# First stage of a two-layer decoder: group mask as its own load, fills on GpSimd, inverse by Ln and Exp, products regrouped

## The chip, the cores and the metric

The kernel runs on all eight cores of one Trainium2 chip. Each core takes one of eight batch elements, and no core talks to another. The metric is the device time of the slowest core, in microseconds (us). Of several runs the median is given: 107.03 us for the kernel before (3 runs, 106.53 to 107.17).

## The reference

Each batch element is a matrix x of 128 tokens by 128 features, with a context of 120 rows. Two layers follow each other; each adds a self-attention, a cross-attention to the context and a feed-forward part to x. The change is in the first of the six parts, a linear attention with 16 heads of 8 features:

```python
h = layernorm(x)
Q = elu(h @ Wq.T + bq) + 1
K = elu(h @ Wk.T + bk) + 1
V = h @ Wv.T + bv
KV = einsum('bthd,bthe->bhde', K, V)
Z = 1.0 / (einsum('bthd,bhd->bth', Q, K.sum(axis=1)) + 1e-06)
out = einsum('bthd,bhde->bthe', Q, KV) * Z[..., None]
x = x + out.reshape(b, t, DIM) @ Wo.T + bo
```

The second part is a cross-attention with 16 heads of 64. Its keys and values come from the layer-normed context and from the layer-normed x together, and a mask row says which context rows count. After it come a mixture of experts, a retention, a second cross-attention and a ternary feed-forward.

## The kernel before, in words

Everything fits on the chip at once: x is one 128 x 128 tile, every weight is loaded once, and no loop runs over tiles. The five engines (TensorE, VectorE, ScalarE, GpSimd, SyncE) each have an instruction list written out by hand. An engine works through its list in order; semaphores join the lists (`wait_ge` waits, `then_inc` signals). So an instruction that waits holds up all that stand behind it on its engine.

SyncE starts most loads in one queue: x, the context, the bias row, the mask row (twice), then the second part of `lin` (signal `block_in`: the group mask `block`, the output weight `wo`, `experts`), then the weights of the later parts. ScalarE starts three loads ahead of its own work: the constants, the first part of `lin` (`lin_in`: wk, wq, wv) and the context key weights (`k0_in`).

The first stage on TensorE, in order:

- products of a tile of ones into a spare bank (`keep_warm`, `psum<-warm_b`), which nobody reads, between the real ones;
- the transposition of xn, the normed x (L358), then the one-row products that lay the biases bk and bv into the banks (L342: one row of ones times the bias row);
- the products k, q and v (L346), and the transposition of the normed context (L383);
- kv, the product of K and V with a column of ones beside V (`psum<-v,k_f`), and the residual x laid into bank 0 (L338);
- the one-row product of the bias bo, and one that turns the mask row into a column (`psum<-ones_b,mrow`);
- the denominator (`la_den`, L346 `psum<-q_f,kv_b`) and the numerator (`la_num`);
- the first half of the context keys (`psum<-c0T,xat_sb`), then the output projection (L346 `psum<-lin_sb,o_T`), the second half, the first half of the context values (`psum<-xat_sb,c0T`), the transposition for the cross-attention, the second half of the values;
- the queries and keys of the cross-attention (`psum<-hT,xat_sb`), and then the first guard product (L471, from the mask row), with which the softmax of the cross-attention begins.

A 32-bit product runs as two instructions, which the rows count apart ("halves" below).

VectorE makes the statistics of x (L774, L779), then fills of zeros and constants (L813 `mrow`, L815 `p_c`, L816 `ak_r`), then xn (L818), for which it needs the reciprocal root of the variance from GpSimd (L1324). Then come the context's statistics, hT (the copy of the transposed xn), and the two elu functions, with the exponentials from ScalarE, which give k_f and q_f. L848 and L769 multiply kv by the group mask into kv_b. Then two reciprocals over half of the columns each (L854) and two products (L769 `o_T`) make the attention's output.

Of the kernel before, what the change touches and what calls it, by code (L numbers as in the profile page):

```python
# [32 lines left out]
ACT = mybir.ActivationFunctionType  # L33
# [3 lines left out]
S, D = 128, 128  # L37
S2 = 120
# [21 lines left out]
def columns(*names):  # L60
# [33 lines left out]
    "x_in", "con_in", "lin_in", "bias_in", "block_in", "ctx_in", "mask_in", "rows_in",  # L94
# [11 lines left out]
    "warm_ok", "ones_ok", "sel_ok", "mask_row", "mask_col", "mask_zero", "mask_ok",  # L106

    "la_k", "la_q", "la_v", "la_kneg", "la_kexp", "la_qneg", "la_qexp", "la_kf", "la_qf", "la_vf", "la_kvsum",
    "la_sums", "la_kvm", "la_den", "la_num", "la_o", "la_out",
# [18 lines left out]
def build_program():  # L128
# [13 lines left out]
    with ctx:  # L142
# [151 lines left out]
        def _(sp):  # L294
# [12 lines left out]
            piece(lin, lin_d, LIN, "block", "experts", "block_in")  # L307
# [15 lines left out]
        def _(pe):  # L323
# [60 lines left out]
            keep_warm(BANK + 2 * S, 6)  # L384
# [9 lines left out]
            lay_bias(bank(0, D), "bo", start=False)  # L394
            pe.wait_ge(s["mask_row"], 2)
            one(bank(5, 1, slice(0, S2)), mrow[0:1, :], ones_b[0:1, 0:1]).then_inc(s["mask_col"], 1)
# [7 lines left out]
            def context_keys(g):  # L404
                for i in range(4):
                    last = one(bank(5 + g)[:, i * S2:(i + 1) * S2], part(xat0, XAT0, "k", (4 * g + i) * 128, 128), c0T[:])
                last.then_inc(s["cx_k0"], 1)
# [5 lines left out]
            pe.wait_ge(s["mask_ok"], 1)  # L413
            pe.wait_ge(s["k0_in"], 16)
            context_keys(0)
            pe.wait_ge(s["block_in"], 16)
            pe.wait_ge(s["la_o"], 2)
            add_to(bank(0, D), o_T[:], part(lin, LIN, "wo")).then_inc(s["la_out"], 1)
            context_keys(1)
            pe.wait_ge(s["v0_in"], 16)  # L420
            context_values(0, 7)
            turn_h(XATT0, 3)
# [332 lines left out]
        def _(dve):  # L755
# [52 lines left out]
            V.memset(v_1[:, D:D + 1], 1.0).then_inc(s["ones_ok"], 1)  # L808

# [3 lines left out]
            V.memset(mrow[:], 0.0).then_inc(s["mask_zero"], 1)  # L813
            for i in range(2):
                V.memset(p_c[i][96:128, :], 0.0).then_inc(s["at_zero"], 1)  # L815
            V.tensor_copy(ak_r[:, :, KEYS:], wide(ones_f[:, 0:PADDED - KEYS], PAIRS[0]))  # L816
# [29 lines left out]
            dve.wait_ge(s["block_in"], 16)  # L846
# [3 lines left out]
            dve.wait_ge(s["la_den"], 1)  # L850

            half = [slice(i * S // 2, (i + 1) * S // 2) for i in range(2)]
            for h in half:
                V.reciprocal(den[:, h], bank(1, 2 * S)[:, S:][:, h]).then_inc(s["v_link"], 1)  # L854
                links[0] += 1
            dve.wait_ge(s["la_num"], 1)
            for i, h in enumerate(half):
# [626 lines left out]
```

## Time and profile before

| what | value |
|---|---|
| median of 3 runs | 107.03 us (106.53 to 107.17) |
| the profiled execution, its own time | 107.12 us |
| its longest span (core 3), first to last instruction | 105.6 us |
| spans of cores 0 to 7 | 105.2, 103.5, 103.2, 105.6, 104.0, 104.6, 103.2, 103.6 us |
| mean granted clock of cores 0 to 7 | 0.999, 0.984, 0.993, 1.000, 0.967, 0.967, 0.998, 0.981 |
| TensorE busy on core 3 | 97.6 us, 92% of the span |
| VectorE, ScalarE, GpSimd busy on core 3 | 56.9, 51.1, 19.9 us |
| share of the chain that ended last on TensorE | 76% |

The profile is one execution. The span of a core runs from its first to its last instruction; the time of the execution is somewhat longer. A row of the timeline gives the start, the time taken, the engine, the source line, the operation, output<-inputs, partitions x elements, how many instructions are merged into it, and in brackets how long the engine stood idle before it and what ended that. "PE" is TensorE. The clock column (PEclk) is the share of TensorE's full clock that was granted.

### The profile page before, as it was taken

How to read it: one execution, taken by the hardware profiler on the slowest of the kernel's cores; microseconds unless marked ns; L12 is line 12 of the kernel's file. 1: busy time of each engine (PE TensorE's matmuls, PEld its weight loads, DVE VectorE, ACT ScalarE, POOL GpSimd, SP SyncE). 2: the span in 40 equal slices, each digit the busy share in tenths (PEclk: the TensorE clock that was granted, in tenths of full speed). 3: DMA queues.
4: the chain of work that ended last, by engine and by line, in shares of the span. 5: the costliest groups of instructions: out<-in, count | busy, mean ns of one | idle time of the engine just before them, and what ended most of it. 6: DMA issues, size and time to landing. Idle time of an engine off the chain costs nothing.

```text
span 105.6 us, 2282 instructions; the slowest of 8 cores (103.2 to 105.6 us)
## 1 busy us (share of the span) xinstructions
PE 97.6 (92%) x729; PEld 72.6 (69%) x729; DVE 56.9 (54%) x172; ACT 51.1 (48%) x110; POOL 19.9 (19%) x29
## 2 busy tenths in 40 slices
PE   4969999999999999998999999998999998989990
PEld 1357897787677777748998955985944775664570
DVE  3575352178858574625969752771464496043331
ACT  0504125954694557776775000389810454672080
POOL 0222002820252600269000021000402101302000
PEclk9999999999999999999999999999999999999999
DMA  1999999999999820000000000000000000000000
GB/s 37 128 248 199 254 394 381 328 306 318 317 350 346 323 106 0 0 6 0 0 3 0 6 0 0 0 0 0 0 6 3 0 0 0 6 6 0 0 0 25
DMA packets 2457, 10.81 MB, mean 102 GB/s; under 512 B 276, under 2 KB 1037, under 8 KB 1805
## 3 DMA queue, kind: packets, MB, share of 16 engines
q1 hardware_dynamic: 2013, 9.85, 29.2%
q10 hardware_dynamic: 432, 0.81, 4.1%
q8 instruction: 6, 0.10, 0.4%
q14 instruction: 6, 0.05, 0.1%
HBM read 10.60 MB, written 0.07 MB: 101 GB/s over the span
## 4 chain that ended last, share of the span: by engine, by line
PE 76%; DVE 8%; issue 5%; ACT 4%; DMA 2%; POOLq 1%; DVEq 0%; ACTq 0%
PE psum L328 41%; PE psum L547 5%; PE psum L506 3%; PE psum L492 3%; PE psum L640 3%; PE psum L556 3%; PE psum L346 3%; PE psum L524 3%; DMA x_sb<-x 2%; DVE nmax L897 2%; PE psum L495 2%; PE psum L342 2%; PE psum L707 2%; PE psum L352 1%; PE psum L358 1%
## 5 line engine op out<-in xcount | busy, mean ns | idle before, releaser
L328 PE MATMUL psum<-warm_b 128*128 128x512 bf16 (+1 forms) x71 | 19.4, 408 | 1.7 <-DVE warm_b L794 1.5
L328 PEld LDWEIGHTS psum<-warm_b 128*128 128x128 bf16 x71 | 7.1, 105 | 8.9 <-issue 4.5
L1324 POOL TENSOR_TENSOR rstd<-ag,half_n 128x1 f32<-128x1 f32 x6 | 3.2, 541 | 36.0 <-DVE ag L779 31.8
L1123 ACT ACT_TABLE_LOAD x6 | 7.7, 1283 | 2.6 <-DVE v L808 2.5
L328 PE MATMUL psum<-hT,moe_sb 128*128 128x128 f32 (+1 forms) x68 | 8.4, 278 | 0.0
L1363 POOL TENSOR_TENSOR p_s<-p_c,p_l 128x512 f32<-128x512 f32 x4 | 5.1, 1276 | 16.2 <-ACT p_l L1212 13.9
L328 PEld LDWEIGHTS psum<-hT,moe_sb 128*128 128x128 f32 (+1 forms) x68 | 7.8, 189 | 0.1
L769 DVE TENSOR_TENSOR o_t<-psum,inverse 128x128 f32<-128x128 f32 x12 | 3.0, 287 | 9.0 <-ACT inverse L1224 7.9
L897 DVE TENSOR_REDUCE nmax<-psum 128x4 f32<-128x992 f32 x6 | 7.1, 1186 | 0.5 <-PE psum L475 0.5
L769 DVE TENSOR_TENSOR arena<-psum,rows_sb 128x512 f32<-128x512 f32 (+1 forms) x8 | 4.5, 558 | 4.6 <-PE psum L328 4.5
L328 PEld LDWEIGHTS psum<-hT,xat_sb 128*128 128x128 f32 x48 | 5.5, 192 | 1.2 <-issue 1.2
L1294 ACT ACTIVATE arena<-psum 64x512 f32<-64x512 f32 x2 | 1.2, 594 | 10.5 <-PE psum L328 10.5
L1340 POOL TENSOR_TENSOR wv_lo<-xat_sb,wv_hi 128x512 fp32r<-128x512 f32 x3 | 3.8, 1270 | 12.6 <-ACT wv_hi L1159 12.6
L328 PE MATMUL psum<-hT,xat_sb 128*128 128x128 f32 x48 | 5.8, 278 | 0.0
L328 PEld LDWEIGHTS psum<-hT,ret_sb 128*128 128x128 f32 x48 | 5.4, 192 | 0.6 <-issue 0.6
L328 PE MATMUL psum<-hT,ret_sb 128*128 128x128 f32 x48 | 5.6, 276 | 0.1
L492 PE MATMUL psum<-aq,ak 64*120 64x128 f32 x48 | 5.2, 289 | 0.4 <-DVE nmax L897 0.4
L547 PE MATMUL psum<-p_c,v_c 120*64 120x128 f32 x48 | 5.0, 281 | 0.6 <-DVE o_t L769 0.4
L492 PEld LDWEIGHTS psum<-aq,ak 64*120 64x120 f32 x48 | 3.6, 179 | 2.3 <-issue 2.3
L1273 ACT ACTIVATE arena<-psum,con_sb 128x128 f32<-128x128 f32 x16 | 4.5, 362 | 1.2 <-PE psum L328 1.2
L967 DVE SCALAR_TENSOR_TENSOR arena<-psum,con_sb,arena 128x128 f32<-128x128 f32 x16 | 4.8, 342 | 0.6 <-ACT arena L1273 0.6
L495 PE MATMUL psum<-aq,ak 64*128 64x128 f32 x48 | 4.8, 272 | 0.0
(228 smaller groups left out, 203.4 us busy)
## 6 DMA issues: line engine op xcount, KB each, us to landing
ret_sb<-ret SPq DMA_DIRECT2D x1, 2048.0 KB, 27.5
xat_sb<-xat SPq DMA_DIRECT2D x3, 512.0 KB, 10.2
xat_sb<-xat SPq DMA_DIRECT2D x1, 1280.0 KB, 13.6
down_sb<-down SPq DMA_DIRECT2D x1, 1152.0 KB, 22.7
moe_sb<-moe SPq DMA_DIRECT2D x1, 1104.0 KB, 16.2
moe_sb<-moe SPq DMA_DIRECT2D x1, 1024.0 KB, 19.4
rows_sb<-rows SPq DMA_DIRECT2D x1, 632.0 KB, 11.1
xat_sb<-xat ACTq DMA_DIRECT2D x1, 512.0 KB, 7.4
```

The costliest lines, as they stand in the source:

```text
L328: return mm(out, w, m, start=True, stop=True)
L492: mm(bank(b + h, rows=slice(0, S2))[:, i * S:(i + 1) * S], ak[half, p, 0:S2], aq[half, p, :], start=(i == 0), stop=False, skip_group_check ...
L495: mm(bank(b + h)[:, (2 + i) * S:(3 + i) * S], ak[half, p, S2:KEYS], aq[half, p, :], start=False, stop=False, skip_group_check=True)
L547: last = mm(weighed_in(a, u, i)[half, :], v[a][:, 4 * u + 2 * i + h, :], p[u % 2][0:rows_, at:at + S], start=((i == 0 or u == units - 1) a ...
L769: return V.tensor_tensor(out, a, b, ALU.mult)
L897: V.tensor_reduce(out, src, AX_X, ALU.max, negate=True).then_inc(s["at_max"], 1)
L967: V.scalar_tensor_tensor(out=out, in0=up, scalar=b, in1=g, op0=ALU.add, op1=ALU.mult)\
L1123: A(warm[:, at:at + 1], ones_f[0:1, 0:1], func)
L1273: A(si[:, j, i * S:(i + 1) * S], bank(1 + j % 2)[:, i * S:(i + 1) * S], ACT.Silu, bias=vec("bg", 4 * j + i)).then_inc(s["mo_silu"], 1)
L1324: P.tensor_tensor(rstd[:, 0:1], ag[:, 1:2], half_n[:], ALU.pow).then_inc(s["ln_rstd"], 1)
L1340: P.tensor_tensor(wv_lo[:, at], part(tile, table, "v", i * BANK, BANK), wv_hi[:, at].bitcast(F32), ALU.subtract).then_inc(s["wv_lo"], 1)
L1363: P.tensor_tensor(p_s[:], p_c[u % 2][:], p_l[u % 2][:], ALU.add).then_inc(s["at_added"], 1)
```

## The change

Six edits, all in the first stage:

1. The group mask `block` (64 KB) is loaded by ScalarE's queue between the first part of `lin` and the context key weights, with a signal of its own (`groups_in`). SyncE's load of the second part of `lin` keeps `wo` and `experts`.
2. The zero fills of `p_c` and `mrow` move from VectorE to the head of GpSimd's list. The constant columns of `ak_r` stay on VectorE but stand ahead of the wait for x.
3. Another 512 keep-warm columns stand between the context's transposition and kv.
4. Behind the residual product, 512 keep-warm columns take the place of the bias bo and of the mask column; these two stand behind the numerator now, the mask column in bank 3 instead of 5.
5. The inverse of the denominator is Ln and then Exp with a scale of -1 on ScalarE, over all 128 columns, and one product on VectorE makes `o_T`.
6. Only the first two of eight context keys stand ahead of the output projection, instead of four; the wait for the mask column moves from the head of the context keys to the transposition for the cross-attention.

TensorE around kv: L383 is the context's transposition, `warm_b` the tile of ones, `v,k_f` kv, `x_sb` the residual, `bias_sb` the bias bo, `mrow` the mask column and `q_f,kv_b` first the denominator.

```order
 L383 MATMUL psum<-con_sb,cn 128x120
-L328 MATMUL psum<-warm_b 128x512
+L328 MATMUL psum<-warm_b 128x512 x2
 L328 MATMUL psum<-warm_b 128x256
 L328 MATMUL psum<-v,k_f 128x129
 L338 MATMUL psum<-x_sb,con_sb 128x128
-L342 MATMUL psum<-bias_sb,ones_f 128x128
-L328 MATMUL psum<-ones_b,mrow 120x1
+L328 MATMUL psum<-warm_b 128x512
 L346 MATMUL psum<-q_f,kv_b 128x128
```

Two products of 512 columns come in, one ahead of kv and one ahead of the denominator, and the two one-row products go out from there.

TensorE behind the denominator: the first row is the numerator, `c0T,xat_sb` the context keys, `lin_sb,o_T` the output projection.

```order
 L328 MATMUL psum<-q_f,kv_b 128x128
-L328 MATMUL psum<-c0T,xat_sb 128x120 x4
+L328 MATMUL psum<-ones_b,mrow 120x1
+L342 MATMUL psum<-bias_sb,ones_f 128x128
+L328 MATMUL psum<-c0T,xat_sb 128x120 x2
 L346 MATMUL psum<-lin_sb,o_T 128x128
-L328 MATMUL psum<-c0T,xat_sb 128x120 x4
+L328 MATMUL psum<-c0T,xat_sb 128x120 x6
```

The one-row products stand between numerator and keys now, and two of the keys have gone behind the projection.

GpSimd at its start: `p_c` and `mrow` are the fills, `rstd<-ag,half_n` is the reciprocal root that xn needs.

```order
 L129 MEMSET const-uint8-127 128x1
-L1317 UNCONDITIONAL_BRANCH
-L1324 TENSOR_TENSOR rstd<-ag,half_n 128x1
-L1346 TENSOR_TENSOR crstd<-crstd,half_n 120x1
-L1351 TENSOR_SCALAR mrow<-mrow 1x120 x2
```

```order
+L1315 UNCONDITIONAL_BRANCH
+L1342 MEMSET p_c 32x512 x2
+L1344 MEMSET mrow 128x120
+L1322 TENSOR_TENSOR rstd<-ag,half_n 128x1
+L1348 TENSOR_TENSOR crstd<-crstd,half_n 120x1
+L1353 TENSOR_SCALAR mrow<-mrow 1x120 x2
```

Three fills now stand ahead of the first root; the rest of GpSimd's list keeps its order.

The diff, without the two lists of signal names, which gain `groups_in`, `zero_ok`, `la_log` and `la_inv`:

```diff
-            piece(lin, lin_d, LIN, "block", "experts", "block_in")
+            piece(lin, lin_d, LIN, "wo", "experts", "block_in")
...
             tr(bank(4, S2), cn[:], ident[0:S2, 0:S2]).then_inc(s["cx_turned"], 1)
-            keep_warm(BANK + 2 * S, 6)
+            keep_warm(2 * BANK + 2 * S, 6)
...
             lay(bank(0, D), x[:])
-            lay_bias(bank(0, D), "bo", start=False)
-            pe.wait_ge(s["mask_row"], 2)
-            one(bank(5, 1, slice(0, S2)), mrow[0:1, :], ones_b[0:1, 0:1]).then_inc(s["mask_col"], 1)
+            keep_warm(BANK, 6)
...
             one(bank(2, S), kv_b[:, 0:D], q_f[:]).then_inc(s["la_num"], 1)
 
-            def context_keys(g):
-                for i in range(4):
+            pe.wait_ge(s["mask_row"], 2)
+            one(bank(3, 1, slice(0, S2)), mrow[0:1, :], ones_b[0:1, 0:1]).then_inc(s["mask_col"], 1)
+            lay_bias(bank(0, D), "bo", start=False)
+
+            def context_keys(g, some=range(4)):
+                for i in some:
                     last = one(bank(5 + g)[:, i * S2:(i + 1) * S2], part(xat0, XAT0, "k", (4 * g + i) * 128, 128), c0T[:])
-                last.then_inc(s["cx_k0"], 1)
+                    if i == 3:
+                        last.then_inc(s["cx_k0"], 1)
...
             pe.wait_ge(s["cx_gain"], 1)
-            pe.wait_ge(s["mask_ok"], 1)
             pe.wait_ge(s["k0_in"], 16)
-            context_keys(0)
+            context_keys(0, (0, 1))
             pe.wait_ge(s["block_in"], 16)
-            pe.wait_ge(s["la_o"], 2)
+            pe.wait_ge(s["la_o"], 1)
             add_to(bank(0, D), o_T[:], part(lin, LIN, "wo")).then_inc(s["la_out"], 1)
+            context_keys(0, (2, 3))
             context_keys(1)
             pe.wait_ge(s["v0_in"], 16)
             context_values(0, 7)
+            pe.wait_ge(s["mask_ok"], 1)
             turn_h(XATT0, 3)
...
+            V.tensor_copy(ak_r[:, :, KEYS:], wide(ones_f[:, 0:PADDED - KEYS], PAIRS[0]))
 
 
             dve.wait_ge(s["x_in"], 16)
             statistics(x[:]).then_inc(s["ln_var"], 1)
-            V.memset(mrow[:], 0.0).then_inc(s["mask_zero"], 1)
-            for i in range(2):
-                V.memset(p_c[i][96:128, :], 0.0).then_inc(s["at_zero"], 1)
-            V.tensor_copy(ak_r[:, :, KEYS:], wide(ones_f[:, 0:PADDED - KEYS], PAIRS[0]))
             dve.wait_ge(s["ln_rstd"], LINEAR + 1)
...
-            dve.wait_ge(s["block_in"], 16)
+            dve.wait_ge(s["groups_in"], 16)
             dve.wait_ge(s["la_kvsum"], 1)
...
-            dve.wait_ge(s["la_den"], 1)
-
-            half = [slice(i * S // 2, (i + 1) * S // 2) for i in range(2)]
-            for h in half:
-                V.reciprocal(den[:, h], bank(1, 2 * S)[:, S:][:, h]).then_inc(s["v_link"], 1)
-                links[0] += 1
             dve.wait_ge(s["la_num"], 1)
-            for i, h in enumerate(half):
-                dve.wait_ge(s["v_link"], links[0] - 1 + i)
-                mul(o_T[:, h], bank(2, S)[:, h], den[:, h]).then_inc(s["la_o"], 1)
-
+            dve.wait_ge(s["la_inv"], 1)
+            mul(o_T[:], bank(2, S), den[:]).then_inc(s["la_o"], 1)
...
             for tile, src, (lo, hi), done in ((lin, lin_d, (LIN["wk"][0], sum(LIN["wv"])), "lin_in"),
+                                              (lin, lin_d, (LIN["block"][0], sum(LIN["block"])), "groups_in"),
                                               (xat0, xat0_d, (XAT0["k"][0], sum(XAT0["k"])), "k0_in")):
...
             context_gain(0)
+            act.wait_ge(s["la_den"], 1)
+            A(den[:], bank(1, 2 * S)[:, S:], ACT.Ln).then_inc(s["la_log"], 1)
+            act.wait_ge(s["la_log"], 1)
+            A(den[:], den[:], ACT.Exp, scale=-1.0).then_inc(s["la_inv"], 1)
             act.wait_ge(s["mask_col"], 1)
-            A(mcol[:], bank(5, 1, slice(0, S2)), ACT.Copy).then_inc(s["mask_ok"], 1)
+            A(mcol[:], bank(3, 1, slice(0, S2)), ACT.Copy).then_inc(s["mask_ok"], 1)
             context_gain(1)
...
+            for i in range(2):
+                P.memset(p_c[i][96:128, :], 0.0).then_inc(s["at_zero"], 1)
+            pool.wait_ge(s["at_zero"], 2)
+            P.memset(mrow[:], 0.0).then_inc(s["mask_zero"], 1)
             pool.wait_ge(s["ones_ok"], 1)
             root(LINEAR)
```

## Rows read from the trace of the kernel before

**Rows 1.** Stretches of core 3: limits, length, busy time by engine (instructions), clock, DMA.

```profile
10.23:22.85 12.62, 12.62 (x66) 10.76 (x67) 4.76 (x14) 6.58 (x16) 3.45 (x4) 1.00 1.00 328
22.85:105.60 82.75, 77.17 (x639) 57.48 (x638) 46.54 (x123) 41.98 (x90) 14.55 (x17) 1.00 0.18 61
```

**Rows 2.** Stretches of core 6, kv to the guard product and from there on.

```profile
9.83:20.49 10.66, 10.09 (x66) 8.11 (x68) 4.76 (x14) 6.70 (x16) 3.46 (x4) 1.00 1.03 332
20.49:103.20 82.71, 77.16 (x639) 57.47 (x638) 46.56 (x123) 41.98 (x90) 14.56 (x17) 1.00 0.20 68
```

**Rows 3.** Timeline of TensorE on core 3.

```profile
6.55 1.22 PE L342 MATMUL psum<-bias_sb,ones_f 1*128 1x128 f32 x4
...
9.37 0.85 PE L328 MATMUL psum<-warm_b 128*128 128x512 bf16 x2
...
10.79 0.64 PE L338 MATMUL psum<-x_sb,con_sb 128*128 128x128 f32 x2
11.36 0.79 PE L342 MATMUL psum<-bias_sb,ones_f 1*128 1x128 f32 x2
...
13.10 1.90 PE L328 MATMUL psum<-c0T,xat_sb 128*128 128x120 f32 x8
...
16.93 1.29 PE L328 MATMUL psum<-xat_sb,c0T 128*120 128x512 f32 x2
...
18.17 1.02 PE L328 MATMUL psum<-xat_sb,c0T 128*120 128x512 f32 x2
```

**Rows 4.** Timeline of TensorE on core 6.

```profile
10.40 0.43 PE L338 MATMUL psum<-x_sb,con_sb 128*128 128x128 f32 x2
10.76 0.48 PE L342 MATMUL psum<-bias_sb,ones_f 1*128 1x128 f32 x2
...
11.18 0.49 PE L346 MATMUL psum<-q_f,kv_b 128*128 128x128 f32 x2
...
11.77 1.12 PE L328 MATMUL psum<-c0T,xat_sb 128*128 128x120 f32 x8
13.22 0.46 PE L346 MATMUL psum<-lin_sb,o_T 128*128 128x128 f32 x2 [0.32 <-DVE o_T L769]
...
15.67 0.30 PE L358 MATMUL psum<-con_sb,xn 128*128 128x128 f32 x1 [0.25 <-DVE xn L790]
```

**Rows 5.** Timeline of TensorE on core 5, kv.

```profile
9.70 0.77 PE L328 MATMUL psum<-v,k_f 128*128 128x129 f32 x2 [0.72 <-DVE k_f L841]
```

**Rows 6.** Stretches of core 5: kv to the guard product, and 12 to 15 us.

```profile
9.70:21.81 12.11, 12.11 (x66) 10.38 (x67) 4.75 (x14) 6.49 (x15) 3.70 (x5) 0.74 0.99 308
12.00:15.00 3.00, 3.00 (x16) 3.00 (x16) 1.27 (x4) 0.67 (x2) 0.00 (x0) 0.50 0.96 284
```

**Rows 7.** Timeline of GpSimd (POOL) and VectorE (DVE) on core 3.

```profile
4.37 0.54 POOL L1324 TENSOR_TENSOR rstd<-ag,half_n 128x1 f32<-128x1 f32 x1 [3.68 <-DVE ag L779]
...
4.52 1.02 DVE L815 MEMSET p_c<- 32x512 f32 x2 [0.16 <-issue]
...
5.69 0.34 DVE L818 TENSOR_SCALAR xn<-x_sb,ag,rstd 128x128 f32<-128x128 f32 x1
...
12.99 0.97 DVE L854 RECIPROCAL den<-psum 128x64 f32<-128x64 f32 x2 [1.39 <-PE psum L346]
...
13.88 0.41 DVE L769 TENSOR_TENSOR o_T<-psum,den 128x64 f32<-128x64 f32 x2
```

**Rows 8.** The page's costliest groups, GpSimd: busy us, mean ns, idle before.

```profile
L1363 POOL TENSOR_TENSOR p_s<-p_c,p_l 128x512 f32<-128x512 f32 x4 | 5.1, 1276 | 16.2 <-ACT p_l L1212 13.9
```

**Rows 9.** Line L1220 on core 3: shortest, median and longest duration in ns.

```profile
L1220 ACT ACTIVATE ln_sum<-psum x6: 384/384/386, 30.9 to 93.2; 128x256 f32<-128x256 f32 x6
```

**Rows 10.** Timeline of ScalarE (ACT) and VectorE on core 3, an exponential and its reader.

```profile
9.02 0.31 ACT L1133 ACTIVATE k_n<-k_n 128x128 f32<-128x128 f32 x1 [5.00 <-DVE k_n L834]
...
9.43 0.23 DVE L839 TENSOR_SCALAR k_n<-k_n 128x128 f32<-128x128 f32 x1
```

**Rows 11.** Timeline of VectorE on core 2, the first product with the group mask.

```profile
10.78 0.29 DVE L848 TENSOR_SCALAR kv_b<-lin_sb,psum 128x128 f32<-128x128 f32 x1 [1.34 <-DMA lin_sb<-lin]
```

More of the change, by code:

```diff
@@ L92 @@
 SIGNALS = (
-    "x_in", "con_in", "lin_in", "bias_in", "block_in", "ctx_in", "mask_in", "rows_in",
+    "x_in", "con_in", "lin_in", "bias_in", "groups_in", "block_in", "ctx_in", "mask_in", "rows_in",
     "k0_in", "q0_in", "v0_in", "o0_in", "moe_in", "up_in", "down_in", "xat1_in", "ret_in", "ffn_in", "out_done",
@@ L104 @@
     "cx_k1_out", "cx_k1_cos", "cx_k1_sin", "cx_k1_ok", "cx_k1_r", "cx_v1", "cx_v1_out",
-    "warm_ok", "ones_ok", "sel_ok", "mask_row", "mask_col", "mask_zero", "mask_ok",
+    "warm_ok", "ones_ok", "zero_ok", "sel_ok", "mask_row", "mask_col", "mask_zero", "mask_ok",
     "la_k", "la_q", "la_v", "la_kneg", "la_kexp", "la_qneg", "la_qexp", "la_kf", "la_qf", "la_vf", "la_kvsum",
-    "la_sums", "la_kvm", "la_den", "la_num", "la_o", "la_out",
+    "la_sums", "la_kvm", "la_den", "la_log", "la_inv", "la_num", "la_o", "la_out",
     "at_q", "at_k", "at_q_r", "at_k_r", "at_q_out", "at_k_out",
```

## Prediction

> **What bounds the kernel now.** I read the cores first, then the stretch of each up to the first guard product, then TensorE's rows in it. All eight cores run the same program, yet they span 103.2 to 105.6 us. The profiled execution took 107.12 us, 1.52 more than its longest span and 0.09 above the median of 107.03; the sums below are made against 107.12.
>
> Where do the cores part? From the first guard product (L471) to the last instruction, core 3, the slowest, takes 82.75 us and core 6, one of the fastest, 82.71 [rows 1, 2]. So the difference lies before that product, which starts at 22.85 on core 3 and at 20.49 on core 6, and the kernel's time is that start on the slowest core + 82.75 + 1.52. The change moves no instruction behind it.
>
> From the product of keys and values (kv below, `psum<-v,k_f`) to the guard, core 3 needs 12.62 us and core 6 10.66 for the same instructions [rows 1, 2]. On core 3 TensorE is busy for 12.62 of the 12.62: no wait for another engine is left. What differs is the level of its clock. Eight halves of context keys take 1.90 us on core 3 and 1.12 on core 6 [rows 3, 4]. The clock column reads 1.00 on core 3 all the while [rows 1], though these durations are those of the lower of its two levels, 1.2 of 2.4 GHz; on core 5 the column does read 0.50 for that level, between 12 and 15 us [rows 6]. By durations core 6 rose at about 10.5, inside the residual product at 10.40 (0.43 us, where core 3 took 0.64), and core 3 only inside the context values at 16.93 (1.29 us, the next such pair 1.02), at about 17.5 [rows 3, 4].
>
> What did the engine do before? Core 3 ran one-row bias products, four halves from 6.55 and two from 11.36 [rows 3]. Core 6 rose after a stretch of full products. Core 5 had stood 0.72 us waiting for k_f before kv, and from kv on (0.77 us for that pair) it shows the low level [rows 5, 6]. So one-row products and that wait stand where the level is lost or not reached, and the slow cores set the time.
>
> **The change part by part**, on core 3 unless said otherwise.
>
> *Zero fills to GpSimd.* The reciprocal root on GpSimd is done at 4.37 + 0.54 = 4.91, but xn starts at 5.69, because VectorE still works on the fills of p_c (4.52, 1.02 us) and the constant keys [rows 7]. Without them xn starts at about 5.0: -0.69. GpSimd's own price has no row: at least nothing that matters, at most two of its 512-wide additions, 2 x 1.28 [rows 8], which from about 1.1 us end at 3.7, with the mask row near 4.0 and so before the 4.37 at which the root begins. No cost either way here; where x lands earlier, each us beyond the root's start would delay it by as much. What is late next is the load of the bias row, for which the products behind the transposition wait and whose landing has no row, and hT, which stands behind the context's statistics on VectorE. So between 0 and 0.69 comes back; with nothing nearer I take the middle, -0.35.
>
> *512 more keep-warm columns before kv.* At the low level they cost 512 / 1.2 GHz = 0.43. The present 768 columns, from 9.37, last 0.64, to 10.01, and kv starts at 10.23 [rows 1, 3]: 0.22 of it fills a wait. +0.21 on the path. On core 5 all of it goes into the 0.72 wait [rows 5]: nothing there.
>
> *Bias and mask products behind the numerator, 512 keep-warm columns in their place.* On core 6 these stand from 10.76 to the denominator at 11.18, 0.42 us [rows 4]; the columns cost 0.21 at the high level: -0.21, as kv_b is ready by then. The moved ones run while the inverse is made, and half of the context keys (1.12 / 2 = 0.56) go behind the output projection, so nothing is added in front of it. At the low level nothing is hidden: +0.43 for the columns, and the moved products cost what they did.
>
> *Inverse by Ln and Exp.* Now two reciprocals and two products run from 12.99 to 14.29, 1.30 us, and 1.40 with the hop from the denominator [rows 7]. Exp of 128 columns takes 0.31, and its end is 0.10 before the next engine's start [rows 10]; Ln of 256 columns is 0.38 [rows 9], so I take 0.31 for 128. Three hops, Ln, Exp and one product like kv_b's 0.29 [rows 11] make 1.21: -0.19 where TensorE waits for it, as it does for 0.32 us on core 6 [rows 4]. The ends are 0, if TensorE has other work, and the whole wait, -0.32. At the low level TensorE does not wait: 0. No table load is added; Ln's table is the one that the program loads first (L1131), and Exp already runs from it.
>
> *Half of the keys behind the projection.* On core 6 2.45 us pass from projection to transposition, with 0.25 of waiting [rows 4]. Four more halves are 0.56, so 0.31 can stick out; since the same halves are gone ahead of the projection I put +0.04, between -0.25 and +0.31.
>
> *Groups as a load of their own.* On core 2, VectorE waited 1.34 us for the old load before kv_b [rows 11]. That goes, but core 2 is not the slowest: 0. The context keys land later by a 64 KB load and are needed only near 12 us: 0.
>
> *The clock.* What is added is full-array work, and what is taken out of the stretch before 12 us is one-row work and a wait. I take it that the slow cores now rise in that stretch as core 6 does, and that core 5's fall goes. A rise at 17.5 instead of 10.5 costs 12.62 - 10.66 = 1.96, or 0.28 us for each us.
>
> **Sum.** kv starts at 10.23 - 0.35 + 0.21 = 10.09. To the guard 10.66 - 0.21 - 0.19 + 0.04 = 10.30, so with a rise as on core 6 the guard starts at 20.39, and the time is 20.39 + 82.75 + 1.52 = 104.66. But the slowest of eight counts, and it may rise later: at the low level kv, residual, columns, denominator and numerator last until about 12.5, where the one-row products now stand. I take a rise at 12, 1.5 later: + 0.42. **105.1 us.**
>
> **The rivals.**
> - *Forecast, 0.68.* From 104.3 (all of the 0.69, rise at 10.5) to 105.8 (nothing of it, rise near 13).
> - *One core still falls and rises late, 0.14.* As core 5 now: the low level near 9, the high one only after 15. Its path from kv is then 12.11 as now, from its 9.70 [rows 6], since the added columns only fill its wait: the guard starts at 21.81, and the time is 106.1. For it: eight cores in each execution, any of which may do so. Against it: the wait that precedes the fall is filled.
> - *The clock stays as it is on the slowest core, 0.11.* Then TensorE's own work counts: 12.62 + 0.43 = 13.05, from 10.09, so the guard starts at 23.14 and the time is 107.4. For it: the one-row products are only moved. Against it: they are gone from the stretch in which core 6 rose.
> - *Slower, 0.07.* The place is the moved one-row pair. If the added columns do not raise the clock before it, at about 12.5, the pair stands deeper in the run of full products that raised core 3 at 17.5. If the rise comes as long behind the pair as now, it comes 1.3 later, inside the query products, which run at half speed for that time: + 0.65 on the case above, guard at 23.79, 108.1. Whether a rise comes before 12.5 decides.
>
> The Trainium skill, "TensorE: Matmul & The Clock Gate", Part 1, speaks against a change like this one: it puts the penalty of the warm-up at less than 1% of a typical kernel's span and advises against fitting a count of slow products. By that rule at most 1.07 us could come back, and the time would be no less than 106.05, close to the second case. The rows disagree: cores 3 and 6 differ by 2.4 us, 2.2% of the span, nearly all of it before the guard [rows 1, 2]; so the rule's outcome gets no more than the second case's chance.
>
> **Range and chances.** 104.2 to 106.4 holds the forecast with its bounds and the second case; the 0.18 of the last two is left out. About 1% (1.07 us) is what a measurement can tell from no change here. Faster by more: 0.68 and half of 0.14, 0.75. Within 1%: the other half, 0.11, and 0.03 of the slower case, 0.21. Slower by more: 0.04.
>
> **What would show it.** xn near 5.0 on cores where x lands as on core 3; kv still near 10.1; the guard product between 19.9 and 21.2 on the slowest core, and 82.7 us behind it as now; the spans closer together than the present 2.4 us; eight halves of keys in 1.12 us on all cores from about 13 on; 1.2 us from the denominator's end to o_T. The forecast is wrong if a core shows the low level beyond 14 us, if GpSimd's fills reach past 4.3 us, or if a wait for a load stands in front of the bias products for longer than the 0.69 gained.

## The result and the profile after

| | before | changed |
|---|---|---|
| median time of 4 runs each, one chip | 107.05 us (106.53 to 107.17) | 104.22 us (104.02 to 104.50) |
| ratio, 95% interval | | 0.9747 (0.9707 to 0.9786) |
| the profiled execution, its longest span | 107.12, 105.6 us (core 3) | 104.5, 103.0 us (core 3) |
| shortest span of the eight | 103.2 us | 101.2 us |

The change makes the kernel 2.5% faster. In part of the executions, of the kernel before too, the granted clock of some cores is cut to 0.81 from 19.7 to 21.5 us on, behind the first stage, so kernels are compared below by the rows of that stage and by the spans of the cores that were not cut (mean clock above 0.94), and a whole execution's time is given where no core was cut.

The stretches of core 3, from kv to the guard product (L475 now) and from there on, answer to [rows 1]; the columns are limits, length, busy time by engine (instructions), clock, DMA.

```profile
9.90:20.16 10.26, 10.24 (x70) 8.08 (x70) 3.75 (x11) 6.89 (x17) 3.46 (x4) 1.00 0.99 319
20.16:102.96 82.80, 77.21 (x639) 57.45 (x638) 46.60 (x123) 41.98 (x90) 14.53 (x17) 1.00 0.21 72
```

Behind the guard nothing moved (82.80 against 82.75). The first stretch fell from 12.62 to 10.26 us, with more TensorE instructions in it than before. The fastest core, core 2, takes about as long:

```profile
8.33:18.40 10.07, 9.96 (x67) 7.81 (x67) 3.87 (x11) 6.88 (x17) 3.45 (x4) 1.00 1.02 344
```

TensorE on core 3, which answers to [rows 3]; a row is start, time taken, engine, line, operation, and in brackets the idle time ahead and what ended it:

```profile
5.65 0.45 PE L358 MATMUL psum<-con_sb,xn 128*128 128x128 f32 x1 [0.26 <-DVE xn L819]
6.02 1.22 PE L342 MATMUL psum<-bias_sb,ones_f 1*128 1x128 f32 x4
...
8.84 1.27 PE L328 MATMUL psum<-warm_b 128*128 128x512 bf16 x3
9.90 0.64 PE L328 MATMUL psum<-v,k_f 128*128 128x129 f32 x2
10.34 0.52 PE L338 MATMUL psum<-x_sb,con_sb 128*128 128x128 f32 x2
10.69 0.38 PE L328 MATMUL psum<-warm_b 128*128 128x512 bf16 x1
11.09 0.46 PE L346 MATMUL psum<-q_f,kv_b 128*128 128x128 f32 x2
...
12.40 0.70 PE L328 MATMUL psum<-c0T,xat_sb 128*128 128x120 f32 x4
12.95 0.39 PE L346 MATMUL psum<-lin_sb,o_T 128*128 128x128 f32 x2
...
14.51 1.02 PE L328 MATMUL psum<-xat_sb,c0T 128*120 128x512 f32 x2
```

The residual product still begins at the low level and ends at the high one (0.52, between 0.64 and 0.39): the clock rises at 10.6, where it rose at 17.5. The latest rise of the eight cores is at 10.8. No core falls again, where four had, and the first pair of context values takes 1.02, not 1.29. TensorE stands idle for 0.26 ahead of the transposition; before, it had been 0.91:

```profile
6.18 0.45 PE L358 MATMUL psum<-con_sb,xn 128*128 128x128 f32 x1 [0.91 <-DVE xn L818]
```

VectorE, GpSimd and ScalarE on core 3, which answer to [rows 7, 10]:

```profile
1.06 0.98 POOL L1342 MEMSET p_c<- 32x512 f32 x2 [0.38 <-POOLq L129]
2.17 0.20 POOL L1344 MEMSET mrow<- 128x120 bf16 x1
4.50 0.54 POOL L1322 TENSOR_TENSOR rstd<-ag,half_n 128x1 f32<-128x1 f32 x1 [2.13 <-DVE ag L783]
...
5.16 0.34 DVE L819 TENSOR_SCALAR xn<-x_sb,ag,rstd 128x128 f32<-128x128 f32 x1 [0.80 <-POOL rstd L1322]
...
11.65 0.28 ACT L1141 ACTIVATE den<-psum 128x128 f32<-128x128 f32 x1 [1.85 <-PE psum L346]
12.02 0.31 ACT L1143 ACTIVATE den<-den 128x128 f32<-128x128 f32 x1
...
12.43 0.29 DVE L773 TENSOR_TENSOR o_T<-psum,den 128x128 f32<-128x128 f32 x1 [1.03 <-ACT den L1143]
```

GpSimd is done with its fills at 2.4 and idles until the root. xn starts 0.66 behind the root's start, where it was 1.32 [rows 7]. From the denominator's end, 11.55, to the end of o_T pass 1.17 us.

### The profile page after: what moved, and what is told of

It is laid out like the page before. It is cut to its first block, busy times and chain, and to the rows that moved or that the text cites. A ratio compares the mean times of both kernels' runs of the same rounds, so it can differ in the third digit from the quotient of the medians.

```text
span 103.0 us, 2287 instructions; the slowest of 8 cores (101.2 to 103.0 us)
## 1 busy us (share of the span) xinstructions
PE 95.6 (93%) x731; PEld 70.2 (68%) x731; DVE 55.2 (54%) x166; ACT 51.5 (50%) x112; POOL 21.0 (20%) x32
## 4 chain that ended last, share of the span: by engine, by line
PE 76%; DVE 7%; issue 5%; ACT 4%; DMA 3%; POOLq 1%; POOL 1%; DVEq 0%; ACTq 0%
PE psum L328 41%; PE psum L551 5%; PE psum L510 3%; PE psum L496 3%; PE psum L644 3%; PE psum L560 3%; PE psum L528 3%; DMA x_sb<-x 3%; DVE nmax L890 2%; PE psum L346 2%; PE psum L499 2%; PE psum L342 2%; PE psum L711 2%; PE psum L352 2%; PE psum L358 2%
## 5 line engine op out<-in xcount | busy, mean ns | idle before, releaser
L328 PE MATMUL psum<-warm_b 128*128 128x512 bf16 (+1 forms) x73 | 20.2, 411 | 1.8 <-DVE warm_b L798 1.5
L1292 ACT ACTIVATE arena<-psum 64x512 f32<-64x512 f32 x2 | 1.2, 594 | 10.5 <-PE psum L328 10.5
L1338 POOL TENSOR_TENSOR wv_lo<-xat_sb,wv_hi 128x512 fp32r<-128x512 f32 x3 | 3.8, 1270 | 12.3 <-ACT wv_hi L1157 12.3
## 6 DMA issues: line engine op xcount, KB each, us to landing
xat_sb<-xat SPq DMA_DIRECT2D x3, 512.0 KB, 10.6
xat_sb<-xat SPq DMA_DIRECT2D x1, 1280.0 KB, 14.7
```

What stands on the lines that cost most here:

```text
L328: return mm(out, w, m, start=True, stop=True)
L1338: P.tensor_tensor(wv_lo[:, at], part(tile, table, "v", i * BANK, BANK), wv_hi[:, at].bitcast(F32), ALU.subtract).then_inc(s["wv_lo"], 1)
```

## The experiments

The theory was that the gain is TensorE's clock level on the cores that had been late, given by the added full columns and by the one-row products that left the stretch ahead of the denominator. The rival was that it is the shorter chain: fills, group load, inverse.

A core that goes back from the high to the low level has fallen; in the table it counts as fallen where its mean clock is under 0.99. A core that rises late for the first time shows up to 1.00, as core 3 of the kernel before does, though its products have the durations of the low level [rows 1, 3]. The runs lie on three chips, with the kernel before beside them on each (106.59 to 107.10, 106.25 to 107.37 and 106.89 to 107.40 us); the change itself was repeated on the third only.

| kernel | cores | median span | over 103.5 us (of these fallen) | over 104.5 (fallen) | longest | executions with no core cut |
|---|---|---|---|---|---|---|
| before, on these chips | 308 | 104.25 | 216 (116) | 113 (14) | 105.9 | 106.25 to 107.40 (26) |
| the change, both times it was run | 56 | 102.0 | 1 (1) | 0 | 103.7 | 104.02 to 104.50 (4) |
| without both columns | 24 | 103.1 | 6 (4) | 4 (2) | 105.6 | 104.90 |
| without the second columns | 24 | 102.6 | 1 (0) | 1 (0) | 105.6 | 104.89, 107.10 |
| bias bo ahead again | 34 | 102.15 | 2 (1) | 2 (1) | 105.8 | 104.87, 107.37 |
| group mask in the old load | 30 | 103.55 | 15 (13) | 8 (7) | 106.9 | 108.39, 108.48 |
| fills on VectorE | 22 | 103.2 | 9 (0) | 5 (0) | 106.0 | none |
| fills, groups, inverse undone | 90 | 103.5 | 44 (20) | 17 (12) | 106.5 | 105.13 to 108.06 (5) |
| before with the columns alone | 78 | 103.5 | 37 (11) | 19 (4) | 105.9 | 106.65 to 107.48 (9) |
| before with full bias rows alone | 28 | 102.9 | 1 (1) | 0 | 103.8 | 104.56, 105.35 |
| change with full bias rows | 46 | 101.5 | 0 | 0 | 102.6 | none |
| that, hT early | 28 | 101.6 | 0 | 0 | 102.6 | 103.88, 103.91 |
| that, bias row loaded first | 40 | 101.6 | 0 | 0 | 103.0 | 103.68 |

Eight cores run in each execution and the slowest counts, so one core of eight at 105.5 is enough to lose the whole gain.

**Without both columns.**

```diff
-            keep_warm(2 * BANK + 2 * S, 6)
+            keep_warm(BANK + 2 * S, 6)
...
             lay(bank(0, D), x[:])
-            keep_warm(BANK, 6)
```

> The change without its two additions of 512 keep-warm columns (ahead of kv and ahead of the denominator); everything else as changed. Theory (the gain is the clock's level on the cores that rose late): without the columns a wait of some 0.4 to 0.6 us stands ahead of kv on some cores, at least one core shows the low level beyond 13 us, and the time goes back to 106.0 to 107.3. Rival (the gain is the shorter chain: fills, groups, Ln and Exp, the one-row products out of the way): the columns only cost 0.2 to 0.6 us, so the time is 103.6 to 104.3.

Measured: three of eight cores of the profiled execution fall; kv to guard is 11.7 to 12.7 on them. TensorE on core 3, and its stretches 9 to 15 us:

```profile
8.58 0.77 PE L328 MATMUL psum<-v,k_f 128*128 128x129 f32 x2 [0.75 <-DVE k_f L841]
```

```profile
9.00:12.00 3.00, 2.88 (x12) 2.16 (x11) 0.91 (x4) 1.06 (x4) 0.56 (x2) 0.50 1.01 250
12.00:15.00 3.00, 3.00 (x14) 3.00 (x15) 0.60 (x3) 0.55 (x2) 0.54 (x1) 0.50 0.97 354
```

It is the picture of [rows 5, 6]: a wait of 0.75 ahead of kv, then the low level, while the engine is busy. Of the 24 cores 11 fell, of the change's 56 only 3. So the columns are needed against falls, as the theory has it; the one execution without a cut core, 104.90, lies between the two expectations. The late first rise did not come back in the profiled execution (10.7 at the latest), but in another one two cores took 105.2 and 105.3 us at a mean clock of 0.999 and 1.000, as late first rises do; no core of the change's 56 did.

**Before with the columns alone** (both additions, the second ahead of the bias bo).

```diff
             lay(bank(0, D), x[:])
+            keep_warm(BANK, 6)
             lay_bias(bank(0, D), "bo", start=False)
```

> The kernel before with the two additions of 512 keep-warm columns alone (ahead of kv, and ahead of the bias and mask products behind the residual). Theory (clock): no core falls or rises late any more; most of the gain is there, 105.0 to 105.8, what is missing against 104.2 being the head (0.3), the one-row products ahead of the denominator (0.4) and the inverse (0.2). Rival (chain): nothing of the gain is there, and the columns add 0.2 to 0.6 us: 107.2 to 107.7.

Measured: 1.002 (0.999 to 1.005) of before. The theory as stated falls: the columns by themselves give nothing. Fewer cores fall, but the late first rise stays, and it sets the time. Core 7, which rises at about 17.2 and ends last:

```profile
6.57 0.45 PE L358 MATMUL psum<-con_sb,xn 128*128 128x128 f32 x1 [0.91 <-DVE xn L819]
...
12.26 0.79 PE L342 MATMUL psum<-bias_sb,ones_f 1*128 1x128 f32 x2
```

**Fills, group load and inverse undone**, columns and moved products kept.

> The change with three of its edits undone, those that shorten the chain: the zero fills are back on VectorE behind the statistics, the group mask is back in the second part of lin, and the inverse is two reciprocals and two products on VectorE again. The columns and the moved one-row products stay. Theory (clock): 104.5 to 105.4, that is 0.35 for the fills, 0.2 for the inverse and up to 0.5 where the old load lands after kv; no core rises beyond 13 or falls. Rival (chain): 106.2 to 107.1, since nearly all of the gain is undone.

Measured: five executions of 105.13 to 108.06, median 107.59. That misses my theory and is the rival's outcome or worse, yet not the rival's reason: in the profiled execution two cores first rise at about 13, and one falls at 12.3. TensorE, VectorE and two stretches on that core, core 4:

```profile
9.22 0.46 PE L328 MATMUL psum<-v,k_f 128*128 128x129 f32 x2 [0.58 <-DVE k_f L845]
...
10.89 0.46 PE L346 MATMUL psum<-q_f,kv_b 128*128 128x128 f32 x2 [0.77 <-DVE kv_b L852]
```

```profile
10.45 0.29 DVE L852 TENSOR_SCALAR kv_b<-lin_sb,psum 128x128 f32<-128x128 f32 x1 [0.77 <-DMA lin_sb<-lin]
```

```profile
9.00:12.00 3.00, 2.01 (x13) 1.44 (x13) 1.60 (x7) 0.34 (x3) 0.00 (x0) 1.00 1.01 197
12.00:15.00 3.00, 3.00 (x15) 2.75 (x15) 1.32 (x7) 0.72 (x2) 0.49 (x1) 0.55 0.97 386
```

The old load holds VectorE for 0.77 us, and TensorE with it. Between 9 and 12 us TensorE is busy for 2.01 of 3.00, and then the level falls: the clock of the next three is 0.55 on the mean. On core 1, which keeps the high level, kv to guard is 10.41, only 0.34 over the 10.07 of the change. The direct price of the three edits behind kv is a third of a microsecond; core 4 takes 1.89 more, of which its longer wait (0.77 against 0.23) is at most 0.54 and the rest the clock.

New theory: the edits of the chain matter because each takes away a wait that loses or delays the level. So they were undone one at a time.

**Group mask in the old load, all else as changed.**

```diff
-            piece(lin, lin_d, LIN, "wo", "experts", "block_in")
+            piece(lin, lin_d, LIN, "block", "experts", "block_in")
...
-            dve.wait_ge(s["groups_in"], 16)
+            dve.wait_ge(s["block_in"], 16)
```

> The change with the group mask back in the second part of lin; all else as changed. With fills, groups and inverse all undone one core of eight had fallen at 12.3 us, after a wait of 0.77 us for that load ahead of the denominator. Theory A (that wait loses the level; so the load, which the prediction put at nothing, is a part of the gain through the clock): in the profile a core waits over 0.5 us ahead of the denominator and falls after 11, its guard product near 21.5, spans of 104 to 105.5 on some cores: 105.3 to 107. Theory B (the fall came from the later head, so from the fills): the wait costs only itself, at most 0.8 us on a core that has time to spare, no fall: 104.1 to 104.7.

Measured: both executions without a cut core took 108.4 to 108.5 us, beyond theory A's 105.3 to 107 and slower than the kernel before, 1.0118 (1.0063 to 1.0174). Half of the 30 cores are over 103.5, 13 of these 15 fallen. In the profiled execution five of eight cores wait 0.38 to 1.40 us for the load ahead of kv_b, though none falls in it; the longest, on core 2, with TensorE behind it:

```profile
11.01 0.29 DVE L849 TENSOR_SCALAR kv_b<-lin_sb,psum 128x128 f32<-128x128 f32 x1 [1.40 <-DMA lin_sb<-lin]
```

```profile
10.24 0.42 PE L328 MATMUL psum<-warm_b 128*128 128x512 bf16 x1
11.45 0.46 PE L346 MATMUL psum<-q_f,kv_b 128*128 128x128 f32 x2 [0.79 <-DVE kv_b L849]
```

So theory A holds by the spans: without its own group load the change would be a loss. That the level is lost behind this wait is seen in the run above; here it rests on the mean clocks (0.952 to 0.984 on seven of the eight cores over 104.5). The trace of the kernel before shows it too, on core 1, which was at the high level and falls at 11.3:

```profile
10.96 0.46 PE L346 MATMUL psum<-q_f,kv_b 128*128 128x128 f32 x2 [0.87 <-DVE kv_b L848]
...
11.62 1.91 PE L328 MATMUL psum<-c0T,xat_sb 128*128 128x120 f32 x8
```

Not every such wait does it: in that trace core 2 stands idle for 1.14 us at the same place, behind the load of [rows 11], and keeps the high level.

**Fills on VectorE, all else as changed.** The three fills and the constant keys stand behind the statistics of x again, as in the change's diff.

> The change with the zero fills and the constant keys back on VectorE behind the statistics; all else as changed. Theory A (the fills are worth what they delay xn by, 0.3 to 0.6 us, and nothing through the clock): xn near 5.6 on the late cores, kv at 10.2 to 10.5, rises as in the changed kernel or 0.4 later, slowest guard product 20.4 to 20.8: 104.6 to 105.1. Theory B (the wait of 0.6 to 0.8 us for xn that they put ahead of the transposition makes the rise late): cores that rise beyond 12.5, guard at 21 or later: 105.2 to 106.5.

Measured: 9 of 22 cores over 103.5 and none of these fallen: the late first rise is back, as theory B has it; with spans of up to 106.0 and the 1.5 us by which an execution is longer it goes beyond its 105.2 to 106.5. TensorE on core 2, which rises at about 16.9:

```profile
5.92 0.45 PE L358 MATMUL psum<-con_sb,xn 128*128 128x128 f32 x1 [0.67 <-DVE xn L822]
6.30 1.22 PE L342 MATMUL psum<-bias_sb,ones_f 1*128 1x128 f32 x4
...
10.19 0.64 PE L328 MATMUL psum<-v,k_f 128*128 128x129 f32 x2
...
14.76 2.49 PE L328 MATMUL psum<-c0T,xat_sb 128*128 128x120 f32 x12
```

The idle time ahead of the transposition is 0.67 (0.93 on other cores), and the four one-row bias halves follow it at once. In the changed kernel it is 0.26 on core 3. On this core kv starts 0.29 later than on core 3 of the change, but the guard 2.58 later, at 22.74. That the wait ahead of the transposition does it, and not the later start of all that follows, is not shown: core 4 of this execution waits 0.93 there, runs the one-row halves at the low level as well, and rises at about 10.6.

**The second columns alone left out** (the first ones ahead of kv stay).

> The change without the second 512 keep-warm columns (behind the residual); the first 512 (ahead of kv) stay. Without both, three of eight cores had fallen to the low level at 8.6 to 11.7 and the slowest guard product stood at 21.4. If the wait ahead of kv is what loses the level, the first columns are enough: no fall, guard at 19.7 to 20.2 on the slowest core, 103.9 to 104.4. If the stretch from the residual to the denominator loses it (or holds back the late rise), one core falls after 10 or rises beyond 12, and the time is 105 to 106.5.

Measured: one core of 24 over 103.5, but that one at 105.6, with a first rise at about 16.8 in a 107.10 us execution, so the second expectation came; two more cores of the profiled execution fall and are back early enough for spans of 102.9 and 103.0. Falls are on 6 of 24 cores, between the 11 of 24 without both and the 3 of 56 with both. The second columns take part, in the falls and, on that one core, in the late first rise; what the first ones add is not told apart by 6 against 11.

**Bias bo ahead of the denominator again**, the columns kept.

```diff
             keep_warm(BANK, 6)
+            lay_bias(bank(0, D), "bo", start=False)
...
-            lay_bias(bank(0, D), "bo", start=False)
```

> The change with the one-row product of the bias bo (two halves) back ahead of the denominator, behind the second 512 keep-warm columns, which stay; nothing else. Theory A (one-row products in that stretch hold back the rise of the cores that are late): at least one core that rises near 10.7 in the changed kernel rises beyond 13, its guard product starts at 21 or later, and the time is 105.3 to 107. Theory B (what counts is the amount of columns and the waits, and not where the one-row pair stands): rises as in the changed kernel, the pair costs at most its 0.46 us ahead of the denominator, 104.2 to 104.7.

Measured: rises as in the change, the latest at 10.1 in the profiled execution; kv to guard 10.32 to 10.33 on five of eight cores, 0.25 over the change's 10.07. TensorE on core 2:

```profile
9.44 0.48 PE L342 MATMUL psum<-bias_sb,ones_f 1*128 1x128 f32 x2
...
11.66 0.46 PE L346 MATMUL psum<-lin_sb,o_T 128*128 128x128 f32 x2 [0.32 <-DVE o_T L773]
```

The price is the time on the path. Two of 34 cores are late, one of 56 in the change: too few to tell an effect on the clock from none. An execution of 107.37 with one late core says that it is not excluded. The mask product, which stayed behind, was not moved back.

**Bias products made full: which one-row products matter.** The bias row lies in row 0 of a tile of zeros, and all 128 rows are multiplied.

```diff
-        bias = sb("bias_sb", [1, NBIAS])
+        bias = sb("bias_sb", [128, NBIAS])
...
-            load(bias[:], bias_d, "bias_in")
+            sp.wait_ge(s["zero_ok"], 1)
+            load(bias[0:1, :], bias_d, "bias_in")
...
-                return mm(out, ones_f[0:1, :], part(bias, BIAS, name), start=start, stop=False, skip_group_check=True)
+                return mm(out, ones_f[:], part(bias, BIAS, name), start=start, stop=False, skip_group_check=True)
...
+            P.memset(bias[:], 0.0).then_inc(s["zero_ok"], 1)
```

On the kernel before, alone:

> The kernel before with the bias products made full in the same way, and nothing else changed. Theory A (products of one row lose the level or hold the rise back): the cores no longer fall near 9 and the late ones rise before 12, 105.0 to 105.8. Theory B (the wait ahead of kv loses it, and the columns that are missing there hold the rise back; the rows do not matter): 106.6 to 107.3, with falls near 9 as before.

On the changed kernel:

> The change with the one-row bias products made full: the bias lies in row 0 of a 128-row tile of zeros (filled by GpSimd at its start) and is multiplied by the whole tile of ones; the same sums, the same number of instructions. Theory A (products of one row hold the clock's rise back): the cores that now rise at 9.9 to 10.8 us rise at 6 to 8, which at 0.28 us for each us is 0.6 to 1.1: 103.1 to 103.6. Theory B (only waits and the amount of columns decide, the number of rows does not): 104.0 to 104.5, rises as now.

Measured: alone 0.9814 (0.9717 to 0.9912) of before, 104.56 and 105.35 us; no core of 28 over 104.5, where before 113 of 308 are. Of the two edits made alone on the kernel before it is the one that gives most of the gain, as far as two executions tell, with the fills and the old load still in place. All first rises of its profiled execution are at about 10.5 or before. TensorE on core 0, which waited as long ahead of the transposition as core 3 of the kernel before (0.91), and rises in kv where that one rose at 17.5:

```profile
6.51 0.45 PE L359 MATMUL psum<-con_sb,xn 128*128 128x128 f32 x1 [0.92 <-DVE xn L819]
...
10.18 0.63 PE L329 MATMUL psum<-v,k_f 128*128 128x129 f32 x2
10.64 0.38 PE L339 MATMUL psum<-x_sb,con_sb 128*128 128x128 f32 x2
```

Two cores of that execution do fall, at about 11.3 and 11.7, one behind a wait of 0.65 for the mask row and one behind a wait of 1.00 for kv_b, which the old load holds. On the changed kernel no core of 46 is over 102.6, and the profiled rises are at 4.5 to 7.0. TensorE on core 3:

```profile
5.82 1.20 PE L343 MATMUL psum<-bias_sb,ones_f 128*128 128x128 f32 x4
6.81 0.37 PE L329 MATMUL psum<-warm_b 128*128 128x256 bf16 x1
7.02 0.40 PE L347 MATMUL psum<-lin_sb,hT 128*128 128x128 f32 x2
...
9.14 0.46 PE L329 MATMUL psum<-v,k_f 128*128 128x129 f32 x2 [0.49 <-DVE k_f L843]
```

A full bias half takes as long as a one-row half (1.20 and 1.22 for four at the low level), but the products k behind it already take 0.40. By the rises theory A holds. Cores that rise ahead of their bias halves do so in any version; the others tell. In the profiled executions with one-row halves, of all kernels above, 31 cores ran all four halves at the low level, and none of them rose before 9.4; one more core, with bo ahead again, rose inside its halves. Six cores of each of the two runs with full halves came to them at the low level; they rose at 5.8 to 7.0 on the changed kernel and at 7.1 to 10.5 on the kernel before. No core of these two profiles waits for the bias row, whose load now stands behind the zeros. Theory A's time on the changed kernel is not settled, as every execution had a cut core (the longest of the other cores' spans, 101.7 to 102.6, with the 1.5 us would make 103.2 to 104.1).

All bias products were made full together. But the rises in both runs come before the pair of bo begins (10.87 on core 0 above, 11.14 on core 3), so the one-row products that hold back the rise are above all the four of bk and bv near 6 us, which the change leaves where they were, and not the pair that it moves.

**A faster version.** With the level high everywhere, TensorE waits 0.49 for k_f ahead of kv. So hT was copied ahead of the context's statistics, and the bias of v laid behind q, with the other moves that the expectation names; of the edit these lines:

```diff
-            lay_bias(bank(7, D), "bv")
-            keep_warm(2 * S, 6)
...
+            lay_bias(bank(7, D), "bv")
             add_to(bank(7, D), hT[:], part(lin, LIN, "wv")).then_inc(s["la_v"], 1)
```

> The version with full bias products, with the first stage's head set in another order: hT is copied ahead of the context's statistics, the small constants are made while VectorE waits for the root, the bias of v is laid just ahead of v instead of ahead of k, the context is normed behind the two clipped products, and its transposition stands behind the keep-warm columns. With full rows TensorE waits 0.48 us for k_f ahead of kv on every core, so the chain through hT and k_n decides. If hT's place and the second bias pair are what it waits for (hT stands 0.6 us behind the transposition's end, k 0.25 behind hT), kv starts 0.4 to 0.6 earlier, the guard product at 18.9 to 19.2 on the slowest core, and the spans are 101.3 to 101.7: 102.8 to 103.2. If the bias load's landing (up to 5.7) or the context's norm behind it takes the place of that wait, kv stays near 9.1: 103.4 to 103.8.

and then the bias row loaded ahead of the context:

> The version with full bias products and the early hT, with the bias row loaded ahead of the context instead of behind it. There the one core that was late had waited 0.61 us for the bias row and risen at 9.9; the other seven rose before 7.2. If the row lands earlier when it is asked for earlier, that wait goes: kv at 8.4 to 9.0 on all cores, the slowest guard product near 19.2 to 19.5, spans up to 101.9: 103.2 to 103.6. If its landing does not follow the order of the queue, or the context takes its place (its transposition, then ahead of kv), a core of 102.3 to 102.6 remains: 103.8 to 104.1.

Measured: 103.88 and 103.91 us, 0.9711 (0.9674 to 0.9749) of before, and 103.68 with the bias row first. The first missed its 102.8 to 103.2, since one core waits 0.61 for the bias row and rises at 9.9; the second lies between its two expectations. Against the change's 104.02 to 104.50 both are ahead in all three executions, though the intervals against before overlap, so 0.4 us is their likely gain over it, not a settled one.

**The change once more**, on the chip of the runs with the old group load, with the fills on VectorE and with the bias row first.

> The change as it is, once more, beside the three that follow, so that single edits are compared with it on one chip. All theories: 104.0 to 104.6; no core with a span above 103.5 us, no fall, rises not beyond 11.

Measured: 24 cores, median 101.95. Two have fallen, where none was expected, and one of them is at 103.7, over the 103.5 expected. TensorE on it, core 0:

```profile
10.37 0.46 PE L342 MATMUL psum<-bias_sb,ones_f 1*128 1x128 f32 x2
11.74 1.18 PE L328 MATMUL psum<-c0T,xat_sb 128*128 128x120 f32 x4 [0.91 <-DMA xat_sb<-xat]
```

It waits 0.91 us for the context key weights, which are loaded behind the group mask now, and falls at 11.3; its guard starts at 20.89. It is a milder form of the prediction's second case, with another wait as its cause.

## Why the prediction was right, and where it was not

105.1 us with a range of 104.2 to 106.4 was forecast; 104.22 came, 0.02 inside its lower edge, and that it came inside at all is luck. The direction and the place hold: of the 2.62 us between the profiled executions 2.36 lie between kv and the guard on the slowest core. Of these 0.40 is the shorter path, from core 6 before (10.66 [rows 2], rise at 10.5) to core 3 now (10.26, rise at 10.6); the other 1.96 is the clock's level. Term by term, for the profiled execution, the slowest of the four, the sum of 20.81 + 82.75 + 1.52 became 20.16 + 82.80 + 1.5:

- **The later rise, +0.42: this term failed.** It assumed a rise at 12 on the slowest of eight; it came at 10.6 on that core, and at 10.8 at the latest, so next to nothing of the 0.42 came.
- **Fills, -0.35: mis-sized.** From the root's start to the columns ahead of kv it was 5.00 us (4.37 to 9.37 [rows 3, 7]) and is 4.34: the fills gave 0.66, nearly all of the 0.69, and neither the bias row nor hT took it back on core 3. That alone is 0.31; with the root 0.13 later kv started at 9.90 instead of 10.09.
- **More columns ahead of kv, +0.21: held.** From their start to kv it was 0.86 and is 1.06.
- **From kv to the guard 10.30: held,** 10.26. Of the 0.42 that the one-row products took on core 6, the pair of bo alone costs 0.25 where it was put back, and the inverse's 1.21 us is 1.17. Neither the inverse nor the split of the keys was undone by itself.
- **Groups, 0: this step failed.** It priced the wait as a wait, on a core that was not the slowest. With the old load back, half of the cores are late, and 13 of these 15 have fallen: the wait can cost the level of cores that had been in time, as on core 1 of the kernel before.
- **Context keys later, 0: held in the profile, failed on one of the 16 profiled cores of the change,** by 0.91 us of waiting and a fall. That core kept the low level until about 14.7, beyond the 14 us that the prediction named as a sign of being wrong.
- **The reason given for the clock was partly wrong.** The prediction set core 3, with its one-row products, against core 6, which "rose after a stretch of full products". Core 6 ran the same four one-row halves at the low level, and had only waited less ahead of the transposition:

```profile
5.78 0.45 PE L358 MATMUL psum<-con_sb,xn 128*128 128x128 f32 x1 [0.52 <-DVE xn L818]
6.16 1.22 PE L342 MATMUL psum<-bias_sb,ones_f 1*128 1x128 f32 x4
```

The added full columns by themselves gave 1.002. Undone one at a time, the fills bring back late first rises, the group load and the columns above all falls, and the columns a few late first rises. The pair that was moved could not be shown to matter, and the four one-row halves that do were not touched. Of the six one-row halves in [rows 3] I put the weight on the two that the change moves, and the other four carry it.

Of the rivals, the fall that leaves one core late happened in 1 of 11 executions of the change, as far as the cores that were not cut show it; the unchanged clock and the slower case were not seen. The Trainium skill, "TensorE: Matmul & The Clock Gate", Part 1, with its warm-up of less than 1% of the span, would have given 106.05 or more. The measured 104.22 lies below that. The level alone had cost core 3 some 1.96 us (12.62 against 10.66 [rows 1, 2]), 1.9% of its span, so the measurement decides against the rule here. The same section says that one kernel differs from run to run in how many slow products it has; the spans of the kernel before agree, with 216 of 308 cores over 103.5 us and 92 not.

Open: whether it is the wait ahead of the transposition that, together with the one-row halves behind it, delays the rise (with full rows and a wait of 0.92 core 0 rose in kv; with one-row halves and 0.93 one core rose at about 10.6 and others far later), why some waits cost the level and others not, and the shares of the inverse and of the split keys.

## What to carry to other kernels

In a short, serial stage a wait on TensorE can cost more than its length: price each wait, also on a core that is not the slowest, by what follows if the clock's level goes, here 1.9 to 2.6 us more between kv and the guard, behind waits of 0.75 to 0.91 that are in part counted in it; one of 1.14 cost nothing of the kind, so count it as a risk. Look at the spans of all cores over several executions, and ask for each late core whether it fell (mean clock below 1) or never rose (clock column 1.00, but products with the durations of the low level). And where a product of one row stands ahead of the rise, make it a full one with zeros: here it took the same time.

## What the runs showed of the hardware

- Four bias halves with 1 active row and with 128 take 1.22 and 1.20 us at the low level, yet with 128 rows the late rises are gone: no core of the 114 with full rows in the change is over 103.0 us.
- The clock column read 1.00 while products still had the durations of the low level, on cores that had not risen yet; so a mean clock of 1.000 stood for the slowest core before, and for all five cores over 104.5 with the fills on VectorE.
- GpSimd takes 0.98 us for the two fills of 32 x 512, VectorE took 1.02 [rows 7], so these fills moved at no cost, as it idled.
